# Second attention of a two-layer block: another order of its work on five engines, bias and mask summed on GpSimd one head ahead

## The chip, the cores and the metric

One core of a Trainium2 chip. The time is the device time of one execution in microseconds, all data on the device. TensorE (PE in the profile; its weight loads are PEld), VectorE (DVE), ScalarE (ACT) and GpSimd (POOL) each run their own instruction stream; SyncE (SP) issues the transfers. The streams meet only at semaphores: a wait stops its engine's whole stream.

## The reference, cut to what matters

Two layers on x (8 blocks of 128 rows, 512 columns): attention and a mixture of experts, then a second attention and a gated feed-forward part with packed weights. The second attention, with 32 heads of 128, is the one in question:

```python
xn = rmsnorm(layernorm(x)) * ln_weight
h_q, h_k, h_v = xn @ w_q.T, ctx @ w_k.T, ctx @ w_v.T          # 32 heads of 128
score = einsum('bqhd,bkhd->bhqk', h_q, h_k) + position_bias   # bias per head, the same for all 8 blocks
score = where(mask, score, -inf)                              # mask per block, the same for all heads
p = where(mask, softmax(score), 0)
x = layernorm(x) + einsum('bhqk,bkhd->bqhd', p, h_v) @ w_out.T
```

## The kernel before, in words

The order of every engine's work is written out by hand, with a counting semaphore for each kind of step. Keys and values of all heads are computed early in the program and lie in HBM (k1_d, v1_d). The second attention runs over 16 pairs of heads (`pair(i, par)`: pair 0, a loop over two pairs, three last ones). Within a pair, j is the head and f the half of the 8 blocks: four blocks of 128 x 128 scores fill one PSUM bank.

Products in fp32 precision are made of three fp32r products (`product`, lines 319 to 321): each operand is split into a high part, copied by ScalarE (`high`, `q_highs`, `q_diff_highs`, `ot1_evac`), and a rest, subtracted by GpSimd or VectorE (`low`, `q_lows`, `q_diff_lows`, `ot1_lo`).

For each head and half:

- TensorE: `scores` (L2119); ScalarE then VectorE make p; `p_transposes` (L347); `values` (L2171); its result, split in two (o_t1), goes into `outs`, the output products of the pair before (two tiles of 512 columns for each half, six instructions a tile).
- VectorE: `sums`: score plus bias (L1717), plus mask (L1720), negated maximum (L1722), a floor on it (L1725). Then `inverse` of the sum of exps, `ot1_lo` (L1787), `add_o` (L1771, the output product onto x), `pair_sums`.
- ScalarE: `pt1_evac` (L1215, transposed p out of PSUM), `exps` (L1161, four Exp of 128 x 128 with a per-row bias and an accumulated sum), `ot1_evac` (L1221).
- GpSimd: `normalised` (L833, p times the inverse).

The queries of a pair come from seven products (`queries`, s = 0 to 6; a scheme with seven products instead of eight for a 2 x 2 block product), each 128 weights by 512 columns in six instructions, whose results VectorE adds up (`pair_sums`, and `q_copy` on ScalarE for s = 0). Their weight operands are sums and differences that GpSimd makes (`q_diffs`, `q_diff_lows`). Queries of pair i + 1 run among the work of pair i, and the softmax works one head ahead of the transposes.

p1, bank 2 + f, sm1 and p_t1 have one half each for f = 0 and 1, used by every head in turn. So exps of the next head's half f wait until the transposes have read it:

```python
act.wait_ge(pt1_mm, 2 * n + f - 1)
```

The raw weight blocks (two w_out, two w_q for a pair) pass through four slots (`raw`); SP loads them, the k and v of the head two further on and its bias in one queue, in program order, each behind the wait for its buffer. Before the loop, `xs_sums`, `xb_lows` and `xs_lows` prepare the activations' operands of the seven products while TensorE computes values of the last heads (`fill`).

## Time and profile before

| | us |
|---|---|
| median of three runs | 1786.53 (1785.95 to 1786.82) |
| the profiled execution | 1786.16 |
| its span | 1784.4 |
| PE busy | 1673.4 (94%) |
| DVE busy | 1296.4 (73%) |
| ACT busy | 730.1 (41%) |
| POOL busy | 744.1 (42%) |

An instruction's row gives its start from the span's beginning and its duration; the square bracket is the idle time of its engine just before it and what ended that. The granted clock is TensorE's, as a share of its full speed. L followed by a number is a line of the kernel; a line can be that of a helper (L311 is `low`, L307 `high`, L303 `load`).

### The profile page before, as it was taken

How to read it: one execution, taken by the hardware profiler on the slowest of the kernel's cores; microseconds unless marked ns; L12 is line 12 of the kernel's file. 1: busy time of each engine (PE TensorE's matmuls, PEld its weight loads, DVE VectorE, ACT ScalarE, POOL GpSimd, SP SyncE). 2: the span in 40 equal slices, each digit the busy share in tenths (PEclk: the TensorE clock that was granted, in tenths of full speed). 3: DMA queues.
4: the chain of work that ended last, by engine and by line, in shares of the span. 5: the costliest groups of instructions: out<-in, count | busy, mean ns of one | idle time of the engine just before them, and what ended most of it. 6: DMA issues, size and time to landing. Idle time of an engine off the chain costs nothing.

```text
span 1784.4 us, 27434 instructions
## 1 busy us (share of the span) xinstructions
PE 1673.4 (94%) x8424; PEld 1387.3 (78%) x8424; DVE 1296.4 (73%) x2290; ACT 730.1 (41%) x1864; POOL 744.1 (42%) x591
## 2 busy tenths in 40 slices
PE   7999999999999999999999978898888889889998
PEld 5777888888888888888878767777777777768887
DVE  7769667668878777877844766677677677787675
ACT  4233222424544454544553544444444444443221
POOL 3345444445445544544523535344443434322221
PEclk9999999999999999999999999999999999999999
DMA  4455555451211210210113233232232322313331
GB/s 146 122 167 178 196 199 153 148 152 50 66 42 35 71 48 28 66 59 18 53 54 101 76 102 106 74 116 94 83 116 73 104 87 103 109 49 106 106 106 48
DMA packets 121897, 169.98 MB, mean 95 GB/s; under 512 B 9440, under 2 KB 62944, under 8 KB 121824
## 3 DMA queue, kind: packets, MB, share of 16 engines
q1 hardware_dynamic: 112480, 164.66, 28.4%
q10 hardware_dynamic: 9344, 4.40, 0.9%
q8 instruction: 39, 0.64, 0.1%
q14 instruction: 34, 0.28, 0.1%
HBM read 124.99 MB, written 44.04 MB: 95 GB/s over the span
## 4 chain that ended last, share of the span: by engine, by line
PE 62%; issue 16%; DVE 11%; POOL 7%; DMA 2%; ACT 1%; SPq 1%; POOLq 0%; DVEq 0%; ACTq 0%
PE bank L319 18%; PE bank L321 17%; PE bank L320 17%; PE bank L347 4%; PE bank L1914 3%; POOL p L833 2%; PE bank L2171 2%; DMA raw<-l_q_dram 1%; DVE w_o L311 1%; PE bank L2119 1%; POOL w_o L311 1%; POOL ws L822 1%; POOL wop L444 1%; DVE raw L1343 1%; DVE sm L1720 1%
## 5 line engine op out<-in xcount | busy, mean ns | idle before, releaser
L319 PE MATMUL bank<-w_o,o_t 128*128 128x512 f32 x512 | 212.6, 415 | 16.7 <-POOL w_o L311 15.1
L444 POOL TENSOR_TENSOR wop<-raw,wop 128x1024 fp32r<-128x1024 f32 x60 | 145.7, 2434 | 194.5 <-ACT wop L908 194.5
L321 PE MATMUL bank<-w_o,o_t 128*128 128x512 f32 x512 | 201.2, 393 | 0.0
L320 PE MATMUL bank<-w_o,o_t 128*128 128x512 f32 x512 | 199.7, 390 | 0.0
L833 POOL TENSOR_TENSOR p<-p,inv 128x512 f32<-128x512 f32 x64 | 66.7, 1043 | 266.5 <-DVE inv L1734 266.5
L1161 ACT ACTIVATE p<-sm,nmx 128x128 f32<-128x128 f32 x256 | 99.6, 390 | 155.4 <-DVE nmx L1725 155.4
L758 POOL TENSOR_TENSOR q_sq<-q_raw 128x512 f32<-128x512 f32 x64 | 71.2, 1112 | 166.1 <-ACT q_raw L921 166.1
L319 PEld LDWEIGHTS bank<-w_o,o_t 128*128 128x128 f32 x512 | 96.2, 188 | 37.3 <-issue 18.5
L319 PE MATMUL bank<-wop,cb 128*128 128x512 f32 x280 | 113.9, 407 | 11.2 <-DVE wop L1389 5.7
L908 ACT ACTIVATE wop<-raw 128x1024 fp32r<-128x1024 f32 x62 | 64.7, 1059 | 145.9 <-PE bank L321 140.1
L989 ACT ACTIVATE p_t<-bank 128x512 fp32r<-128x512 f32 x64 | 38.3, 599 | 201.5 <-PE bank L347 201.5
L319 PE MATMUL bank<-cb,xn_t 128*128 (+1 forms) x288 | 118.7, 412 | 0.0
L321 PEld LDWEIGHTS bank<-w_o,o_t 128*128 128x128 f32 x512 | 96.0, 188 | 22.7
L1019 ACT ACTIVATE p<-sm,sc 128x128 f32<-128x128 f32 x256 | 99.7, 391 | 33.9 <-DVE sc L1403 33.9
L321 PE MATMUL bank<-cb,xn_t 128*128 (+1 forms) x288 | 113.1, 393 | 0.0
L320 PE MATMUL bank<-cb,xn_t 128*128 (+1 forms) x288 | 112.3, 390 | 0.0
L320 PE MATMUL bank<-wop,cb 128*128 128x512 f32 x280 | 111.8, 399 | 0.0
L321 PE MATMUL bank<-wop,cb 128*128 128x512 f32 x280 | 111.8, 399 | 0.0
L320 PEld LDWEIGHTS bank<-w_o,o_t 128*128 128x128 f32 x512 | 96.7, 189 | 17.0
L2171 PE MATMUL bank<-p_t,v 128*128 128x128 f32 x512 | 71.8, 284 | 33.5 <-DVE o_t L1787 33.5
L2171 PEld LDWEIGHTS bank<-p_t,v 128*128 128x128 f32 x512 | 64.0, 196 | 45.2 <-issue 44.9
L1401 DVE TENSOR_TENSOR sm<-bank,m 128x512 f32<-128x512 f32 x64 | 44.2, 691 | 73.7 <-PE bank L1914 73.6
(259 smaller groups left out, 4754.1 us busy)
## 6 DMA issues: line engine op xcount, KB each, us to landing
v_d<-stg SPq DMA_DIRECT2D x64, 256.0 KB, 2.5
k_d<-stg SPq DMA_DIRECT2D x64, 256.0 KB, 2.1
raw<-l_q_dram SPq DMA_DIRECT2D x64, 256.0 KB, 3.4
raw<-l_o_dram SPq DMA_DIRECT2D x64, 256.0 KB, 3.5
k_t<-k_d SPq DMA_DIRECT2D x32, 512.0 KB, 4.9
v<-v_d SPq DMA_DIRECT2D x32, 512.0 KB, 3.3
raw<-l_k_dram SPq DMA_DIRECT2D x19, 512.0 KB, 4.5
pk<-f_p_dram SPq DMA_DIRECT2D x33, 256.0 KB, 3.7
```

What stands on the lines that cost most here:

```text
L319: pe.matmul(dst, lh, rh, start=(first and k == 0), stop=False)
L320: pe.matmul(dst, lh, rl, start=False, stop=False)
L321: last = pe.matmul(dst, ll, rh, start=False, stop=(final and k == n - 1))
L347: last = pe.transpose(bank[:, dst, k * P:(k + 1) * P], src[:, k * P:(k + 1) * P], ident[:, :])
L444: eng.tensor_tensor(wop[:, g % RING, 1], raw_block(W_OPERAND[g % STEPS]), wop[:, g % RING, 0].bitcast(F32), ALU.subtract).then_inc(op_low, 1)
L758: pool.tensor_tensor(q_sq[:, :], q_raw[:, b % 2, :], q_raw[:, b % 2, :], ALU.mult).then_inc(q_squared, 1)
L833: pool.tensor_tensor(p1[:, f], p1[:, f], over(inv1[:, f], P), ALU.mult).then_inc(p1_norm, 1)
L908: act.activation(wop[:, g % RING, 0], raw_block(W_OPERAND[s]), ACT.Copy).then_inc(op_high, 1)
L1019: e = act.activation(p0[:, h, :], sm0[:, h, :], ACT.Exp, bias=sc0[:, 5, h:h + 1], accum_out=sc0[:, 6, h:h + 1])
L1161: e = act.activation(p1[:, f, b, :], sm1[:, f, b, :], ACT.Exp, bias=nmx1[:, f, b:b + 1], accum_out=sum1[:, f, b:b + 1])
L1914: mm = pe.matmul(bank[:, 4, h * P:(h + 1) * P], q_t[:, h * P:(h + 1) * P], rhs, start=True, stop=True)
L2171: mm = pe.matmul(bank[:, 5, b * P:(b + 1) * P], v1[:, j, 4 * f + b, :], p_t1[:, f, b * P:(b + 1) * P], start=True, stop=True)
```

## The change

- Bias and mask of a head are summed on GpSimd into a new tile bm, one head ahead (`bias_mask`); VectorE's `sums` adds bm to the scores in PSUM and no longer adds the mask.
- The normalisation of p moves from GpSimd to ScalarE: four Identity activations with a per-row scale for each half.
- `xs_lows` moves from GpSimd to VectorE, and `q_diff_lows` is split into two instructions.
- The raw weights of a pair come in the order w_out, w_out, w_q, w_q, all loaded at its start; GpSimd makes the rests of both w_out blocks in the first half of the pair.
- VectorE's, ScalarE's and TensorE's orders within a pair change: `ot1_lo` of half 0 and `inverse` ahead of the query sums, `exps` and one `normalised` ahead of `pt1_evac(1)`, query 2 ahead of the transposes of half 1, query 6 ahead of the second output tiles of the second head.
- Before pair 0, five query products run ahead of the first scores instead of three.

```diff
+        bm = at("bm", [P, 2, 4, P], R + 108 * KB)
...
         def l1_items(i, j):
             if isinstance(i, int) and i >= H // 2 - 2:
-                return [(l1e_c, 0, 2 * (i - (H // 2 - 2)) + j, "o")]
-            return [(l1_c, i, 1, "q0"), (l1_c, i, 2, "q1"), (l1_c, i, 3, "o")] if j else [(l1_c, i, 0, "o")]
+                return [] if j else [(l1e_c, 0, 2 * (i - (H // 2 - 2)) + k) for k in range(2)]
+            return [(l1_c, i, 2 * j + k) for k in range(2)]
...
-            return [(l1_c, i - 2, 1 + j) for j in range(2)]
+            return l1_items(i - 2, 1)
...
-                    for chunks, t, k, what in l1_items(i, j):
-                        src = row(l1_o, n) if what == "o" else row(l1_q, 2 * i + (4 if what == "q0" else 5))
-                        load(sp, chunks, t, k, src)
+                    if j == 0:
+                        for k, (chunks, t, c) in enumerate(l1_items(i, 0)):
+                            load(sp, chunks, t, c, row(l1_o, 2 * i + k))
+                        for k, (chunks, t, c) in enumerate(l1_items(i, 1)):
+                            load(sp, chunks, t, c, row(l1_q, 2 * i + 4 + k))
                     if not late:
                         sp.wait_ge(s1_mm, 2 * n + 2)
-                        sp.wait_ge(s1_biased, 2 * n + 2)
+                        sp.wait_ge(s1_step, 2 * n + 2)
                         sp.dma_start(b_sb[:, j, :], b_src).then_inc(bias_loaded[j], 16)
                         sp.wait_ge(pv1_mm, 2 * n + 2)
                         sp.dma_start(v1[:, j], v_src).then_inc(v1_loaded[j], 16)
...
-                pool.tensor_tensor(ws[:, 1], wd[:, :, :], ws[:, 0].bitcast(F32), ALU.subtract).then_inc(ws_low, 1)
...
-            def normalised(i, j, f):
                 k = 4 * i + 2 * j + f
-                pool.wait_ge(p1_inv, 2 * k + 2)
-                pool.tensor_tensor(p1[:, f], p1[:, f], over(inv1[:, f], P), ALU.mult).then_inc(p1_norm, 1)
...
+                for k in (0, 2):
+                    pool.tensor_tensor(ws[:, 1, k:k + 2], wd[:, k:k + 2, :], ws[:, 0, k:k + 2].bitcast(F32), ALU.subtract).then_inc(ws_low, 1)
+            def bias_mask(i, j, f):
                 k = 4 * i + 2 * j + f
+                if f == 0:
+                    pool.wait_ge(bias_loaded[j], 16 * i + 16)
+                if not (isinstance(i, int) and i + j == 0):
+                    pool.wait_ge(s1_biased, k - 1)
+                pool.tensor_tensor(bm[:, f], m1[:, 4 * f:4 * f + 4, :], repeat(b_sb[:, j, :], 4), ALU.add).then_inc(s1_step, 1)
...
             pool.wait_ge(f0_mm, NB)
             q_diffs(0)
             q_lows(0, 0)
-            xs_lows(0)
             q_diff_lows(0)
-            for p in range(1, 4):
-                xs_lows(p)
             q_diffs(1)
             q_lows(1, 1)
-            normalised(0, 0, 0)
-            normalised(0, 0, 1)
+            pool.wait_ge(gate_step, 5)
+            bias_mask(0, 0, 0)
+            bias_mask(0, 0, 1)
             q_diff_lows(1)
+            bias_mask(0, 1, 0)
+            bias_mask(0, 1, 1)
...
+                if not late:
+                    bias_mask(i + 1, 0, 0)
+                    bias_mask(i + 1, 0, 1)
+                for k, (chunks, t, c) in enumerate(l1_items(i, 0)):
+                    low(pool, chunks, t, c, w_o1[:, par, k, 1, :], w_o1[:, par, k, 0, :])
+                if l1_items(i, 1):
+                    q_diffs(i + 2)
+                if not late:
+                    bias_mask(i + 1, 1, 0)
+                    bias_mask(i + 1, 1, 1)
+                if l1_items(i, 1):
+                    q_lows(i + 2, par)
+                    q_diff_lows(i + 2)
             pairs(pool, pair)
...
             def exps(i, j, f):
                 n = 2 * i + j
-                act.wait_ge(s1_floor, 2 * n + f + 1)
+                act.wait_ge(s1_floor, 2 * (2 * n + f) + 2)
...
+            def normalised(i, j, f):
+                k = 4 * i + 2 * j + f
+                act.wait_ge(p1_inv, 2 * k + 2)
+                for b in range(4):
+                    e = act.activation(p1[:, f, b, :], p1[:, f, b, :], ACT.Identity, scale=inv1[:, f, b:b + 1])
+                e.then_inc(p1_norm, 1)
...
             q_highs(1, 1)
             exps(0, 0, 0)
+            normalised(0, 0, 0)
             q_diff_highs(1)
             exps(0, 0, 1)
+            normalised(0, 0, 1)
...
+                    def o_highs():
+                        if not start:
+                            act.wait_ge(x1_ready, NB * i)
+                        for k, (chunks, t, c) in enumerate(l1_items(i, 0)):
+                            high(act, chunks, t, c, w_o1[:, par, k, 0, :])
...
                     pt1_evac(0)
-                    if late:
-                        weights()
+                    if late and j == 0:
+                        o_highs()
                     if more:
                         exps(i + j, 1 - j, 0)
                     ot1_evac(0)
                     if not late and j == 0:
                         q_copy(i + 1)
-                    pt1_evac(1)
                     if more:
                         exps(i + j, 1 - j, 1)
+                        normalised(i + j, 1 - j, 0)
+                    pt1_evac(1)
+                    if not late and j == 0:
+                        o_highs()
+                    if j == 1 and l1_items(i, 1):
+                        q_highs(i + 2, par)
+                    if more:
+                        normalised(i + j, 1 - j, 1)
                     ot1_evac(1)
-                    if not late:
-                        weights()
+                    if j == 1 and l1_items(i, 1):
+                        q_diff_highs(i + 2)
             pairs(act, pair)
...
             ln2_scales(1)
             weighted(2)
             xs_sums(0)
             xb_lows(0)
             weighted(3)
             weighted(4)
+            xs_lows(0)
             xs_sums(1)
             xb_lows(1)
             weighted(5)
             weighted(6)
             weighted(7)
+            xs_lows(1)
             xs_sums(2)
             xb_lows(2)
             xs_sums(3)
             xb_lows(3)
+            xs_lows(2)
+            xs_lows(3)
...
             def sums(i, j, f):
                 k = 4 * i + 2 * j + f
                 dve.wait_ge(s1_mm, k + 1)
-                if f == 0:
-                    dve.wait_ge(bias_loaded[j], 16 * i + 16)
+                dve.wait_ge(s1_step, k + 1)
                 if not (isinstance(i, int) and i + j == 0):
                     dve.wait_ge(p1_exp, k - 1)
-                dve.tensor_tensor(sm1[:, f], bank[:, 2 + f, :].rearrange("p (b n) -> p b n", b=4), repeat(b_sb[:, j, :], 4),
-                                  ALU.add).then_inc(s1_biased, 1)
+                dve.tensor_tensor(sm1[:, f], bank[:, 2 + f, :].rearrange("p (b n) -> p b n", b=4), bm[:, f], ALU.add).then_inc(s1_biased, 1)
                 dve.wait_ge(s1_biased, k + 1)
-                dve.tensor_tensor(sm1[:, f], sm1[:, f], m1[:, 4 * f:4 * f + 4, :], ALU.add).then_inc(s1_step, 1)
-                dve.wait_ge(s1_step, 2 * k + 1)
-                dve.tensor_reduce(nmx1[:, f], sm1[:, f], AX.X, ALU.max, negate=True).then_inc(s1_step, 1)
-                dve.wait_ge(s1_step, 2 * k + 2)
+                dve.tensor_reduce(nmx1[:, f], sm1[:, f], AX.X, ALU.max, negate=True).then_inc(s1_floor, 1)
+                dve.wait_ge(s1_floor, 2 * k + 1)
                 dve.tensor_scalar(nmx1[:, f], nmx1[:, f], -MAX_FLOOR, None, ALU.min).then_inc(s1_floor, 1)
...
-            for s in (1, 2, 3):
+            for s in (1, 2, 3, 4):
                 pair_sums(0, s)
             sums(0, 0, 0)
-            pair_sums(0, 4)
             pair_sums(0, 5)
+            pair_sums(0, 6)
+            inverse(0, 0, 0)
             sums(0, 0, 1)
-            pair_sums(0, 6)
-            for f in range(2):
-                inverse(0, 0, f)
+            inverse(0, 0, 1)
...
+                    def adds(f):
                         if not start:
                             for b in range(4 * j + 2 * f, 4 * j + 2 * f + 2):
                                 add_o(i - 1, b, 6 + b % 2)
...
+                    if more:
+                        sums(i + j, 1 - j, 0)
+                    adds(0)
+                    if more:
+                        sums(i + j, 1 - j, 1)
+                    ot1_lo(i, j, 0, par)
+                    if more:
+                        inverse(i + j, 1 - j, 0)
+                    else:
+                        scale(0, 0, True)
+                        scale(0, 1, True)
+                    if not late:
+                        for s in (5, 6) if j else (1, 2):
+                            pair_sums(i + 1, s)
                     if more:
                         inverse(i + j, 1 - j, 1)
+                    adds(1)
                     ot1_lo(i, j, 1, par)
-                    if not late:
-                        for s in (6,) if j else (2, 3, 4):
-                            pair_sums(i + 1, s)
+                    if not late and j == 0:
+                        pair_sums(i + 1, 3)
+                        pair_sums(i + 1, 4)
...
-            for s in range(3):
+            for s in range(5):
                 queries(0, 0, s)
             scores(0, 0, 0)
-            for s in range(3, 6):
-                queries(0, 0, s)
+            queries(0, 0, 5)
+            queries(0, 0, 6)
             scores(0, 0, 1)
-            queries(0, 0, 6)
...
-                    for s in () if late else (5,) if j else (0, 1):
+                    for s in () if late else (5,) if j else (0, 1, 2):
                         queries(i + 1, 1 - par, s)
                     p_transposes(1)
+                    if not late and j == 1:
+                        queries(i + 1, 1 - par, 6)
                     outs(1)
                     if not more:
                         pe.wait_ge(s1_biased, 2 * H)
                         half_outs((2, 3))
                     values(1)
-                    for s in () if late else (6,) if j else (2, 3, 4):
+                    for s in () if late or j else (3, 4):
                         queries(i + 1, 1 - par, s)
```

## Rows read from the trace of the kernel before

**Rows 1.** Stretches: length; busy us (instructions) of PE, PEld, DVE, ACT, POOL; granted clock, DMA share, GB/s.
```profile
1076.00:1556.00 480.00, 427.59 (x2380) 356.85 (x2380) 340.14 (x602) 204.82 (x641) 199.30 (x176) 1.00 0.28 94
1600.00:1784.00 184.00, 178.15 (x786) 146.37 (x784) 127.53 (x224) 47.29 (x80) 41.81 (x31) 1.00 0.27 89
```

**Rows 2.** TensorE's waits, 1076 to 1556: line, releaser, us in total, times, longest.
```profile
PE bank L2171 <- DVE o_t L1787: 24.8, 28, 1.1
PE bank L319 <- POOL w_o L311: 15.1, 13, 1.2
PE bank L2119 <- DVE q_t L1765: 12.7, 14, 1.0
```

**Rows 3.** Timeline of TensorE, first scores of pairs 1 and 15: start, us, instruction, idle before.
```profile
1076.15 0.59 PE L2119 MATMUL bank<-k_t,q_t 128*128 128x128 f32 x3 [0.98 <-DVE q_t L1765]
...
1556.19 0.49 PE L2119 MATMUL bank<-k_t,q_t 128*128 128x128 f32 x2 [0.78 <-DVE q_t L1765]
```

**Rows 4.** Timeline inside a steady pair: TensorE's pieces in order, and VectorE behind scores.
```profile
1266.29 1.05 PE L2119 MATMUL bank<-k_t,q_t 128*128 128x128 f32 x8
1267.17 0.60 PE L347 MATMUL bank<-ident,p 128*128 128x128 f32 x4
1267.53 0.48 PE L319 MATMUL bank<-w_o,o_t 128*128 128x512 f32 x1
...
1270.39 1.05 PE L2119 MATMUL bank<-k_t,q_t 128*128 128x128 f32 x8
1271.28 1.06 PE L2171 MATMUL bank<-p_t,v 128*128 128x128 f32 x8
1272.09 0.48 PE L319 MATMUL bank<-xs,ws 128*128 128x512 f32 x1
...
1273.55 0.60 PE L347 MATMUL bank<-ident,p 128*128 128x128 f32 x4
...
1267.56 0.69 DVE L1717 TENSOR_TENSOR sm<-bank,b_sb 128x512 f32<-128x512 f32 x1 [0.29 <-PE bank L2119]
```

**Rows 5.** Groups by line and shape: busy us, mean ns, idle before; then timeline rows.
```profile
L1720 DVE TENSOR_TENSOR sm<-sm,m 128x512 f32<-128x512 f32 x64 | 53.8, 840 | 2.2
L1725 DVE TENSOR_SCALAR nmx<-nmx 128x4 f32<-128x4 f32 x64 | 35.3, 551 | 2.2
L1161 ACT ACTIVATE p<-sm,nmx 128x128 f32<-128x128 f32 x256 | 99.6, 390 | 155.4 <-DVE nmx L1725 155.4
L833 POOL TENSOR_TENSOR p<-p,inv 128x512 f32<-128x512 f32 x64 | 66.7, 1043 | 266.5 <-DVE inv L1734 266.5
L1109 ACT ACTIVATE x<-x,nmr,rs 128x512 f32<-128x512 f32 x8 | 5.9, 803 | 0.0
L1215 ACT ACTIVATE p_t<-bank 128x512 f32<-128x512 f32 x64 | 38.3, 598 | 118.0 <-PE bank L347 118.0
...
1030.43 1.51 ACT L1109 ACTIVATE x<-x,nmr,rs 128x512 f32<-128x512 f32 x2
...
1283.95 2.86 POOL L822 TENSOR_TENSOR ws<-wd,ws 128x1024 fp32r<-128x1024 f32 x1
1285.29 1.54 DVE L1725 TENSOR_SCALAR nmx<-nmx 128x4 f32<-128x4 f32 x1
```

**Rows 6.** Pair 0: timeline of TensorE at values, and a stretch as in rows 1.
```profile
1054.29 2.05 PE L2171 MATMUL bank<-p_t,v 128*128 128x128 f32 x8 [4.79 <-DVE o_t L1787]
...
1054.00:1058.00 4.00, 3.71 (x13) 3.35 (x14) 1.58 (x6) 2.36 (x9) 1.46 (x2) 0.50 0.16 25
```

**Rows 7.** Timeline ahead of the second attention: VectorE, then TensorE.
```profile
1006.29 2.05 DVE L1625 TENSOR_TENSOR xw<-xnr,lnw 128x512 f32<-128x512 f32 x1 [1.45 <-ACT xnr L1104]
1012.75 1.12 PE L347 MATMUL bank<-ident,xw 128*128 128x128 f32 x4 [3.70 <-DVE xw L1625]
```

**Rows 8.** Timeline at the last pair: SP's issues and ScalarE's copy of a w_o block.
```profile
1554.41 0.91 SPq L303 DMA_DIRECT2D raw<-l_o_dram  x2
1558.76 0.63 ACT L307 ACTIVATE w_o<-raw 128x512 fp32r<-128x512 f32 x1 [0.34 <-DMA raw<-l_o_dram]
```

More of the change, by code:

```diff
@@ L1797, in pair @@
                             unpack(0, k, True)
-                    for f in range(2):
-                        if more:
-                            sums(i + j, 1 - j, f)
-                        if f == 1:
-                            ot1_lo(i, j, 0, par)
-                            if more:
-                                inverse(i + j, 1 - j, 0)
-                            else:
-                                scale(0, 0, True)
-                                scale(0, 1, True)
+                    def adds(f):
                         if not start:
@@ L2214, in _ @@
             last = H // 2 - 1
-            wait_low(pe, *o_weight(last, 1))
+            wait_low(pe, *l1_items(last, 0)[1])
             for b in range(NB):
```

52 lines of the change are left out of this document (9 added, 43 removed).

## Prediction

> **What bounds the kernel now.** I read the stretches first, then TensorE's waits, then the timeline of one pair. The stretches say where time can be had: behind the second attention TensorE is busy for 178 of 184 us, so nothing moves there; in the 480 us of the second attention from the second pair on (i = 1 to 14) it is busy 427.6 us, at a granted clock of 1.00 (its 2.4 GHz level), with VectorE, ScalarE and GpSimd at 340, 205 and 199 us [rows 1]. So no engine is the bound there; TensorE is stopped by order and latency. Its waits have three names: the values product on VectorE's rest of o_t (24.8 us), the output product on GpSimd's w_o rest (15.1 us), the scores on the last q_t sum (12.7 us) [rows 2]. They add up to 52.6 us, 3.76 a pair. Pair 1 begins at 1076.15 and pair 15 at 1556.19 [rows 3]: 480.04 / 14 = 34.29 us a pair.
>
> What a pair would take without them I add from starts that follow each other without a wait [rows 4]: scores 0.88, transposes 0.36, two output tiles 2.86, values 0.81, a query product (six instructions) behind values 1.46; another one right behind it takes 1.40, as the second output tile of two does (2.86 - 1.46). A pair has four of each of the first four (19.6) and seven query products, before and after. In the new order they stand in runs of three, two, one and one: 4.26 + 2.86 + 1.46 + 1.46 = 10.0. Sum 29.7. The other bound is 34.29 - 3.76 = 30.5, the idle time alone taken out. I take 29.8, nearer the starts, which hold no restart.
>
> **The change, part by part, in a steady pair.** Times are from TensorE's first scores of a pair. First head: scores 0, transposes 0.9, outs 1.25, scores 4.1, values 5.0, queries 0 to 2 5.8, transposes 10.0, outs 10.4, values 13.2, queries 3 and 4 14.0. Second head: scores 16.9, transposes 17.8, outs 18.1, scores 21.0, values 21.9, query 5 22.7, transposes 24.2, query 6 24.5, outs 26.0, values 28.7.
>
> *VectorE.* Each sums() loses the mask addition (64 x 0.840 = 53.8 us) and keeps one addition out of PSUM (0.69, starting 1.27 behind the scores [rows 4]). Its short floor operation has a mean of 551 ns, and 1.54 us where a GpSimd pass that began before it ran on [rows 5]. ot1_lo(0) now stands ahead of the additions of pair_sums: ready at 7.7 and needed at 13.2, so the 24.8 us of waits at values go as far as o_t is their cause. The last q_t sum ends near 27.5, two us ahead of the next pair: its 12.7 us go. The additions of output tiles that move back by a step free banks that are wanted a half head later: nothing.
>
> *GpSimd.* It gives up 64 normalisations and gets 64 bias-plus-mask additions of the same shape: 1.04 us each [rows 5], no gain and no loss. Each waits for its bias block and for VectorE's addition two halves back, and VectorE's addition waits for it. The first of a pair starts near 8, when the bias block has landed; behind it GpSimd queues the w_o rests, the weight differences and their rests, none of them due before 31. The sums that it feeds come at 18 and, for the second head, in the next pair: some 10 us of slack each. The w_o rests move from the pair's last entry to its first half, done near 17 and wanted 15 us later: the 15.1 us go. The weight loads follow: SP issues both w_o and both q blocks at the start of a pair, ahead of k_t, bias and v; k_t of the next pair is then issued at about 3, needed at 16.9; the bias block is issued near 3.5 and the sum that it feeds needed near 18. Landings of some 4 us (4.35 in [rows 8]) leave both covered.
>
> *ScalarE.* It takes 64 x 4 scaled copies of 128 x 128. No such row exists. From below: an Exp of that size with one pointer takes 390 ns [rows 5], of which about 0.09 overlaps with the next (two 803 ns copies take 1.51 [rows 5]), so 0.30 apart and 1.2 us a call. From above: 0.80 each, the 128 x 512 copy with two pointers [rows 5], 3.2 us a call. Four times the size is farther away, so I take 1.2. By the Trainium skill (ScalarE: Activation LUTs, What ACT_TABLE_LOAD costs: 186 ns plus 0.833 ns an element, 93 for each pointer, 93 overlapping), my estimate would be 1.17 a call and the same sum.
>
> ScalarE has room (204.8 of 480 us busy [rows 1]), but its order is where something is left. The copy of the transposed half p_t(1) now stands behind exps of the next head's half 1 and behind the normalisation of its half 0. Those exps write the very half of p that the transposes at 10.0 read, so they wait for them (the wait on pt1_mm). Before, p_t(1) was copied straight behind its transposes. The chain from the start of these transposes to the values product is now 0.64 (transposes seen by ScalarE) + 4 x 0.39 (exps with accumulator reads) + 1.2 + 0.60 (copy [rows 5]) + 0.15 to 0.2 to TensorE = 4.2 us. TensorE has 0.36 + 2.86 = 3.2 of work to put in between in the first head: it waits 0.95. In the second head query 6 moved in between: 0.36 + 1.46 + 2.8 = 4.6, and it just doesn't wait. So a pair takes 29.8 + 0.95 = 30.7, and 14 pairs give 14 x (34.29 - 30.7) = 50.3 us. With 0.39 apart instead of 0.30 the wait is 1.3; with 0.80 it is 2.9 and the second head waits 1.6 too.
>
> *Ahead of the steady pairs.* The four xs rests go to VectorE (128 x 1024 each, at least twice 0.69, so 1.3 to 1.4 us). GpSimd's difference passes now fall where its xs rests did; VectorE's two-input operations there were held, one of them to 2.05 us, and TensorE stood 3.70 us [rows 7]. The one xs rest ahead of the fifth and sixth weighted tile makes that stand about 1.2 us longer (bounds: 0.3 shorter, 1.5 longer). In pair 0 there are no output products: nothing hides the chain of 4.2 us, so the values at its first half 1 still wait 3.8 (4.79 before, and the granted clock was 0.50, 1.2 GHz, behind it [rows 6]) and those of the second head 2.8. I walk it through with these numbers: first values at 1047.7 (p_t(0) now waits behind the exps and normalisation of half 1), 0.8 and 5.0 for them and three queries (the third waits for q_copy) to the transposes at 1053.5, 4.2 to values at 1057.7, 5.9 at the lower clock to the second head's scores at 1063.6, 6.4 to the end of query 6 at 1070.0, 2.8 of wait and 0.8 of values: pair 1 at 1073.6 instead of 1076.15 [rows 3], -2.5, the 1.2 included. The five queries ahead of the first scores cost nothing by themselves: VectorE's sums before were no earlier. Bounds: -7.5 if the clock stays up, +2 if both gaps cost as before.
>
> *Last pair.* Its two w_o blocks are issued only behind the v block, which waits for values of pair 14. These now end when pair 15 begins, no longer some 2 us ahead of it; the blocks landed 4.35 us behind their issue, and ScalarE already waited 0.34 for one [rows 8]. In pair 15 both copies stand ahead of the exps, which then begin at 5.5 instead of 3; p_t(1) ends at 11.0 and values start at 11.2 instead of 9.0: +2.2 (bounds 0 and 3).
>
> **Sum.** -50.3 - 2.5 + 2.2 = -50.6, on the profiled execution's 1786.16 us (span 1784.4 and 1.76 around it): 1735.6. That execution is 0.4 below the median of the runs shown, so 1736.
>
> **The rivals.**
> 1. *All waits go* (chance 0.13): exps hide better than I count, or the copies are under 0.2 us apart. For it: all else has slack. Against it: the wait on the transposes stands in the code. 14 x (34.29 - 29.8) = 62.9 instead of 50.3: 1723.
> 2. *ScalarE's copies cost more, or VectorE's floor operation is held by GpSimd* (0.19). [Rows 5] give 0.80 as the upper end. At 0.5 apart the first head waits 1.75 and the second 0.4: 14 x 1.2 more, 1753. The new addition on GpSimd starts just when VectorE's ends, so it will meet the floor operation often, for up to 0.4 us (the rest of 1.04 when the reduction of 0.69 is over), in the second head where only 0.4 is spare: up to 6 us, 1742. The Trainium skill (SBUF - State Buffer, Who interferes with whom) has the pair of ports that both share as an exclusive lock, held for a whole instruction. By that rule each such meeting blocks fully; the trace agrees: the floor operation of 1.54 us began at 1285.29 and ended at 1286.83, the GpSimd pass at 1286.81 [rows 5].
> 3. *Slower* (0.04): one gap instead of four. If p_t(1) came not 0.95 but 4.8 us late in each pair, the gap would be that of pair 0, behind which the clock was granted at 0.50 (1.2 GHz) and values took 2.05 [rows 6] instead of 1.06 [rows 4]. At that ratio values and the two query products behind it take 3.5 us more: 29.8 + 4.8 + 3.5 = 38.1 a pair, +53, so 1839. It decides from a p_t(1) that is 4.5 us late (34.29 - 29.8). That needs a normalisation of 4.7 us, above the upper end of 3.2.
> 4. *No change* (0.03): the gain is given back in the first and last pair and by a wait of another name, such as the bias load behind four weight blocks in SP's queue. It has some 10 us of slack, so a landing of over 14 us (4.35 in [rows 8]) would be needed.
>
> My forecast has 0.61. Its own range is 1728 to 1745. The range of 8 in 10 goes to rival 1 below and to the middle of rival 2 above: 1719 to 1757. The chance of being faster by over 0.2% (3.6 us, about what a measurement of this kernel can tell from no change) is 0.93, within it 0.03, slower 0.04.
>
> **What would show it.** In the profile after: none of the three waits of [rows 2] from w_o or the last q_t sum; one wait of about 1 us per pair, at values of the first head's half 1, ended by ScalarE's copy of p_t (L1215 before) and no longer by VectorE; pairs 30.7 us apart; ScalarE's copies near 390 ns; GpSimd's bias additions near 1.04; VectorE's mask line gone; a stop at values in pair 15. I am wrong if the pairs keep over 33 us, if the copies take over 0.6, or if the granted clock falls inside the steady pairs.

## Result, and the profile after

The changed kernel takes 1732.42 us (median of 4 runs, 1731.29 to 1734.2), against 1786.3 (4 runs) for the kernel before it beside it: a ratio of 0.9699, 95% interval 0.9682 to 0.9716. It is 54 us faster; the forecast was 1736. The profiled execution took 1734.2 us, its span 1732.1.

A stretch of the changed kernel, from pair 1 to the start of pair 15 (columns as in [rows 1]), and the view of TensorE's waits from 1076 to 1505:

```profile
1076.00:1501.40 425.40, 415.83 (x2366) 356.71 (x2365) 293.24 (x544) 262.19 (x864) 204.21 (x190) 1.00 0.31 106
```

```profile
PE bank L2184 <- ACT p_t L1216: 9.6, 14, 0.7
```

Where [rows 2] had three names and 52.6 us, one name is left: the values product on ScalarE's copy of the transposes, once a pair. The granted clock is 1.00, as in [rows 1]. The timeline of TensorE shows where the rest of the time lies (start, duration, instruction, idle time before it):

```profile
1012.26 1.12 PE L348 MATMUL bank<-ident,xw 128*128 128x128 f32 x4 [4.29 <-DVE xw L1628]
...
1045.79 2.05 PE L2184 MATMUL bank<-p_t,v 128*128 128x128 f32 x8 [4.08 <-ACT p_t L1216]
...
1053.31 0.60 PE L348 MATMUL bank<-ident,p 128*128 128x128 f32 x4
...
1057.35 1.74 PE L2184 MATMUL bank<-p_t,v 128*128 128x128 f32 x8 [3.44 <-ACT p_t L1216]
...
1071.34 2.04 PE L2184 MATMUL bank<-p_t,v 128*128 128x128 f32 x8 [2.05 <-ACT p_t L1216]
1073.16 1.85 PE L2133 MATMUL bank<-k_t,q_t 128*128 128x128 f32 x8
...
1104.47 0.39 PE L2133 MATMUL bank<-k_t,q_t 128*128 128x128 f32 x2
...
1301.71 1.16 PE L2184 MATMUL bank<-p_t,v 128*128 128x128 f32 x8 [0.68 <-ACT p_t L1216]
...
1501.40 0.83 PE L2133 MATMUL bank<-k_t,q_t 128*128 128x128 f32 x6
...
1513.36 1.16 PE L2184 MATMUL bank<-p_t,v 128*128 128x128 f32 x8 [2.70 <-ACT p_t L1216]
```

L2133 is the first scores product of a pair: pair 1 starts at 1073.16 (1076.15 in [rows 3]), pair 2 at 1104.47, pair 15 at 1501.40 (1556.19). The steady pairs 2 to 14 take (1501.40 - 1104.47) / 13 = 30.53 us each; all fourteen take 428.24 us, where before they took 480.04. So the 52.3 us that the span lost are -51.8 in the steady pairs, -3.0 ahead of them and +2.5 from pair 15 on. Of the -3.0, 0.8 is there already at the first transposes of xw (996.93 against 997.70), ahead of the xs rests and of pair 0; in the profiles of the runs below they start anywhere from 993.8 to 997.2.

ScalarE's timeline in the same pair says why the values at 1301.71 wait. The transposes before them began at 1297.66:

```profile
1298.36 0.40 ACT L1153 ACTIVATE p<-sm,nmx 128x128 f32<-128x128 f32 x1 [2.54 <-PE bank L348]
...
1299.91 1.27 ACT L1160 ACTIVATE p<-p,inv 128x128 f32<-128x128 f32 x4
1301.08 0.58 ACT L1216 ACTIVATE p_t<-bank 128x512 f32<-128x512 f32 x1
1301.56 1.14 ACT L308 ACTIVATE w_o<-raw 128x512 fp32r<-128x512 f32 x2
```

Exponentials from 1298.36 (released by the transposes), the normalisation from 1299.91, and only then the copy that the values need. It ends at 1301.66, and 0.05 us later TensorE runs.

The groups of the operations that were added or shortened (busy us, mean ns, idle before):

```profile
L1160 ACT ACTIVATE p<-p,inv 128x128 f32<-128x128 f32 x256 | 81.2, 390 | 1.9 <-DVE inv L1743 1.9
L830 POOL TENSOR_TENSOR bm<-m,b_sb 128x512 f32<-128x512 f32 x64 | 81.8, 1290 | 100.1 <-DMA b_sb<-bias_dram 68.1 <-DVE sm L1729 31.7
L1734 DVE TENSOR_SCALAR nmx<-nmx 128x4 f32<-128x4 f32 x64 | 29.7, 465 | 2.2
```

### The profile page after: what moved, and what is told of

Same layout as the page of the kernel before. It is cut to its first block, busy times and chain, and to the rows that moved or that the text cites. A ratio compares the mean times of both kernels' runs of the same rounds, so it can differ in the third digit from the quotient of the medians.

```text
span 1732.1 us, 27666 instructions
## 1 busy us (share of the span) xinstructions
PE 1663.3 (96%) x8424; PEld 1389.8 (80%) x8424; DVE 1246.4 (72%) x2230; ACT 797.4 (46%) x2120; POOL 742.0 (43%) x603
## 4 chain that ended last, share of the span: by engine, by line
PE 80%; DVE 8%; ACT 4%; issue 4%; POOL 2%; DMA 1%; SPq 0%; DVEq 0%; ACTq 0%; POOLq 0%
PE bank L320 22%; PE bank L322 22%; PE bank L321 22%; PE bank L348 5%; PE bank L2184 4%; PE bank L1928 3%; PE bank L2133 3%; ACT p L1153 1%; DVE w_o L312 1%; ACT p L1160 1%; POOL wop L445 1%; DVE raw L1346 1%; DVE st L354 1%; DMA raw<-l_k_dram 1%; DVE k_raw L1435 1%
## 5 line engine op out<-in xcount | busy, mean ns | idle before, releaser
L830 POOL TENSOR_TENSOR bm<-m,b_sb 128x512 f32<-128x512 f32 x64 | 81.8, 1290 | 100.1 <-DMA b_sb<-bias_dram 68.1
L320 PE MATMUL bank<-wop,cb 128*128 128x512 f32 x280 | 113.3, 405 | 11.5 <-DVE wop L1392 5.6
L1780 DVE TENSOR_TENSOR x<-bank,x 128x512 f32<-128x512 f32 x128 | 87.3, 688 | 20.8 <-PE bank L322 17.8
L1366 DVE TENSOR_TENSOR stg<-bank,p1t 128x512 f32<-128x512 f32 x96 | 65.7, 688 | 38.1 <-PE bank L322 36.7
```

Of the source, the lines that this page charges most:

```text
L320: pe.matmul(dst, lh, rh, start=(first and k == 0), stop=False)
L830: pool.tensor_tensor(bm[:, f], m1[:, 4 * f:4 * f + 4, :], repeat(b_sb[:, j, :], 4), ALU.add).then_inc(s1_step, 1)
L1366: dve.tensor_tensor(dst, acc, q if s == 6 else p, ALU.add).then_inc(su_dve, 1)
L1780: dve.tensor_tensor(x[:, b, :], bank[:, src, :], x[:, b, :], ALU.add).then_inc(x1_ready, 1)
```

## Experiments

The change does two kinds of things: it reorders the queues of all engines, and it moves two operations of the steady pairs (the sum of bias and mask to GpSimd, the normalisation to ScalarE). The move of the four xs rests to VectorE, ahead of pair 0, and the split of `q_diff_lows` count as part of the order below: every run in the new order has both, and neither was undone by itself. The theory behind the forecast is that the order earns the time and that the moves earn nothing. The rival is that the moves earn it, above all VectorE's lost addition. Each kernel below was timed in five rounds beside the kernel before; ratios are to that kernel, with 95% intervals. All of them keep the whole computation.

**1. The copy ahead of the exponentials.** In ScalarE's body of a pair, one line moves up:

```diff
                         q_copy(i + 1)
+                    pt1_evac(1)
                     if more:
                         exps(i + j, 1 - j, 1)
                         normalised(i + j, 1 - j, 0)
-                    pt1_evac(1)
```

> ScalarE's copy of the second half's transposes stands ahead of the second half's exponentials and of the first half's normalisation again; nothing else is changed. Theory (the order of the queues sets the time, and the one wait that is left stands at the values of the first head's second half, behind those eight activations): the wait of 0.68 us in every steady pair goes, a pair takes 29.8 to 29.9 us instead of 30.53, the three waits of pair 0 (2.05, 3.44 and 2.05) and the 2.70 of the last pair shrink to under 1 each; 14 x 0.7 + 5 + 1.5 = 16 us less than the changed kernel, 1713 to 1720 us. Rival (VectorE's shorter chain earned the gain, the wait is covered or comes back elsewhere): within 3 us of the changed kernel, 1730 to 1735, with another wait of 0.7 us a pair, for instance at the transposes that now get their normalisation later.

Measured: 1714.29 us (1712.75 to 1716.12), 0.9593 (0.9578 to 0.9607), 18 us below the changed kernel. In the timeline of a steady pair the transposes start at 1284.97; ScalarE's copy and TensorE's values then follow, and the last two rows are first scores of pairs 2 and 15:

```profile
1285.61 0.60 ACT L1216 ACTIVATE p_t<-bank 128x512 f32<-128x512 f32 x1 [2.48 <-PE bank L348]
...
1287.64 1.27 ACT L1160 ACTIVATE p<-p,inv 128x128 f32<-128x128 f32 x4
...
1288.18 1.05 PE L2184 MATMUL bank<-p_t,v 128*128 128x128 f32 x8
...
1097.70 0.39 PE L2133 MATMUL bank<-k_t,q_t 128*128 128x128 f32 x2
...
1481.81 0.39 PE L2133 MATMUL bank<-k_t,q_t 128*128 128x128 f32 x2
```

The copy starts 0.64 us behind the start of the transposes instead of 3.42, and the values follow TensorE's own work without a wait. A pair takes (1481.81 - 1097.70) / 13 = 29.55 us, 0.98 less than in the changed kernel. The wait is thus worth more than the 0.68 that stands beside it: values start 4.05 us behind the transposes there and 3.21 here (0.84), and from values to the next scores the restarted TensorE takes 3.77 instead of 3.63 (0.14). Pair 0 did not go as expected: its first wait stays at 4.08 us (the expectation's 2.05 is the duration in that row, not the wait), the second falls from 3.44 to 0.69, the third goes, but scores now wait 2.3 and 1.3 us for the queries' sums on VectorE.

**2. VectorE adds twice again.** All sums on GpSimd go (one call of them is shown); the new order and the normalisation on ScalarE stay:

```diff
-                dve.wait_ge(s1_step, k + 1)
+                if f == 0:
+                    dve.wait_ge(bias_loaded[j], 16 * i + 16)
...
-                dve.tensor_tensor(sm1[:, f], bank[:, 2 + f, :].rearrange("p (b n) -> p b n", b=4), bm[:, f], ALU.add).then_inc(s1_biased, 1)
+                dve.tensor_tensor(sm1[:, f], bank[:, 2 + f, :].rearrange("p (b n) -> p b n", b=4), repeat(b_sb[:, j, :], 4), ALU.add).then_inc(s1_biased, 1)
                 dve.wait_ge(s1_biased, k + 1)
+                dve.tensor_tensor(sm1[:, f], sm1[:, f], m1[:, 4 * f:4 * f + 4, :], ALU.add).then_inc(s1_step, 1)
+                dve.wait_ge(s1_step, k + 1)
...
-                    bias_mask(i + 1, 0, 0)
-                    bias_mask(i + 1, 0, 1)
```

> VectorE adds bias and mask itself in two steps again, GpSimd's sums of bias and mask are gone; the new order and the normalisation on ScalarE stay. Theory (order): VectorE has 28% of its time to spare and the steps behind it have 2 us of cover, so that 0.7 us more in each half's chain moves the time by 0 to 3 us: 1732 to 1736. Rival (the shorter chain of VectorE earned the gain): 32 heads x 2 halves x 0.7 us come back, most of them on the path: 1755 to 1777 us.

Measured: 1733.28 us (1732.47 to 1737.19), 0.9705 (0.9688 to 0.9722): the time of the changed kernel. The groups of VectorE, 1080 to 1480:

```profile
L1712 DVE TENSOR_TENSOR sm<-sm,m 128x512 f32<-128x512 f32 x52 | 47.2, 907 | 1.8
L1717 DVE TENSOR_SCALAR nmx<-nmx 128x4 f32<-128x4 f32 x52 | 11.9, 229 | 1.8
```

The mask addition is back at 907 ns a half, the floor operation falls from 443 to 229 ns, and nothing of it reaches the end. TensorE's wait is the same as in the changed kernel over this stretch (8.9 us, 13 times in both). So VectorE's shorter chain earned nothing here.

**3. The normalisation back on GpSimd.** Its four copies leave ScalarE's queue, and one multiplication a half stands behind the two sums of bias and mask; the sums stay on GpSimd:

```diff
                     bias_mask(i + 1, 0, 0)
                     bias_mask(i + 1, 0, 1)
+                normalised(i, 1, 0)
+                normalised(i, 1, 1)
...
                     bias_mask(i + 1, 1, 0)
                     bias_mask(i + 1, 1, 1)
+                    normalised(i + 1, 0, 0)
+                    normalised(i + 1, 0, 1)
```

> The normalisation is back on GpSimd, one multiplication a half, placed behind the two sums of bias and mask of the same half pair; the sums stay on GpSimd and the order of the other queues stays. Theory: ScalarE's queue is shorter by 1.2 us ahead of the copy that TensorE waits for, so the steady wait of 0.68 us goes: 7 to 14 us less than the changed kernel, 1718 to 1726, as long as GpSimd (0.8 us a half, in a queue that is 43% busy) is not late with the normalised halves. Rival (the move of the normalisation to ScalarE earned part of the gain, because GpSimd's queue held it up): transposes wait on GpSimd in every head, 0.5 to 2 us a pair, 1740 to 1765 us.

Measured: 1719.16 us (1717.24 to 1720.82), 0.9619 (0.9603 to 0.9635). The steady wait is gone, a pair takes 29.55 us as in run 1. The multiplication takes 1.04 us a half, not the 0.8 of the expectation. What it loses against run 1 lies mainly in pair 0, where GpSimd has both jobs: from the first scores of pair 0 to those of pair 1 it takes 35.3 us against 31.5. (By the profiles, another 2.0 us lie ahead of all that differs between the two runs, and 2.3 come back from pair 15 on.) The timeline of GpSimd, ScalarE and TensorE in pair 0:

```profile
1043.36 2.52 POOL L821 TENSOR_TENSOR ws<-wd,ws 128x512 fp32r<-128x512 f32 x2
1045.84 3.71 POOL L835 TENSOR_TENSOR bm<-m,b_sb 128x512 f32<-128x512 f32 x3
...
1049.62 0.40 ACT L1164 ACTIVATE p<-sm,nmx 128x128 f32<-128x128 f32 x1 [7.27 <-DVE nmx L1733]
...
1051.65 0.58 ACT L1127 ACTIVATE q_p<-bank 128x512 f32<-128x512 f32 x1
...
1052.37 0.77 PE L320 MATMUL bank<-xs,ws 128*128 128x512 f32 x1 [6.01 <-ACT q_p L1127]
```

The sums for the second head (L835) stand behind a normalisation and the weights' rests, so that VectorE has them late, the exponentials wait 7.27 us, the copy of the first query product stands behind these, and TensorE stands 6.01 us.

**4. The order alone.** Runs 2 and 3 together: VectorE adds twice, GpSimd normalises, as in the kernel before.

> Both assignments as before the change: VectorE adds twice, GpSimd normalises; only the new order of the queues and of TensorE is kept. Theory: the order alone earns at least nine tenths of the 54 us: 1718 to 1738. Rival (the assignments earned it): at least half of the gain is lost, 1757 to 1785 us.

Measured: 1713.54 us (1710.43 to 1715.45), 0.9593 (0.9579 to 0.9608). The order alone gives 74 us, more than the whole change: below even the time that was expected of it, since the 1.2 us of normalisation are out of ScalarE's chain too, which by run 3 is enough to end the steady wait. From 1076 to 1500 TensorE's waits hold one row, 1.5 us at the last pair's values. The first scores of pairs 2 and 15, and a stretch of the steady pairs:

```profile
1095.01 1.06 PE L2116 MATMUL bank<-k_t,q_t 128*128 128x128 f32 x8
...
1479.11 1.06 PE L2116 MATMUL bank<-k_t,q_t 128*128 128x128 f32 x8
```

```profile
1080.00:1480.00 400.00, 400.00 (x2305) 347.94 (x2304) 320.24 (x583) 192.44 (x619) 191.01 (x186) 1.00 0.31 108
```

A pair takes (1479.11 - 1095.01) / 13 = 29.55 us, and TensorE is busy in all 400 us: from here on its own work is the bound.

**5. Query 6 late.** One step of TensorE's order is undone, with VectorE's sum of that product:

```diff
                     p_transposes(1)
-                    if not late and j == 1:
-                        queries(i + 1, 1 - par, 6)
                     outs(1)
...
                     values(1)
-                    for s in () if late or j else (3, 4):
+                    for s in () if late else (6,) if j else (3, 4):
```

> Of the changed kernel's order one step is undone: the last query product of a pair stands behind the values of the second head again, and VectorE's sum of it behind the second half's low part. Theory: TensorE has then only 3.1 us of work between the second head's second transposes and its values, against a chain of 4.2 us on ScalarE, so the second head gets the wait that now only the first head has, 0.7 to 1.0 us a pair, and the scores of the next pair wait for the query's sum as well, 0.5 to 1.5 us: 14 x 1.2 to 2.5 = 17 to 35 us more than the changed kernel, 1749 to 1767. Rival (the place of one product does not matter, since the sum of all work is the same): within 4 us, 1730 to 1737.

Measured: 1771.23 us (1769.42 to 1775.04), 0.9918 (0.9902 to 0.9934), 39 us above the changed kernel, more than expected. TensorE's waits, 1080 to 1480:

```profile
PE bank L2133 <- DVE q_t L1774: 16.6, 12, 1.5
PE bank L2184 <- ACT p_t L1216: 16.4, 24, 0.7
```

Both named waits came: values now wait in both heads (24 times in 12 pairs), and the scores wait up to 1.5 us for the query's sum. Undoing the place of this one product gives back 39 of the 54 us. Such steps, undone one at a time, do not add up to the gain: run 6 gives back more than all of it.

**6. VectorE's queue in the old order.** Within the pairs; all else as changed:

```diff
-                    def adds(f):
+                    for f in range(2):
+                        if more:
+                            sums(i + j, 1 - j, f)
+                        if f == 1:
+                            ot1_lo(i, j, 0, par)
+                            if more:
+                                inverse(i + j, 1 - j, 0)
...
                         if not start:
                             for b in range(4 * j + 2 * f, 4 * j + 2 * f + 2):
                                 add_o(i - 1, b, 6 + b % 2)
...
-                    if more:
-                        sums(i + j, 1 - j, 0)
-                    adds(0)
-                    if more:
-                        sums(i + j, 1 - j, 1)
-                    ot1_lo(i, j, 0, par)
-                    if more:
-                        inverse(i + j, 1 - j, 0)
...
-                    if not late:
-                        for s in (5, 6) if j else (1, 2):
-                            pair_sums(i + 1, s)
+                        if f == 0 and not late:
+                            pair_sums(i + 1, 5 if j else 1)
                     if more:
                         inverse(i + j, 1 - j, 1)
-                    adds(1)
                     ot1_lo(i, j, 1, par)
-                    if not late and j == 0:
-                        pair_sums(i + 1, 3)
-                        pair_sums(i + 1, 4)
+                    if not late:
+                        for s in (6,) if j else (2, 3, 4):
+                            pair_sums(i + 1, s)
```

> The changed kernel with VectorE's queue alone back in the order before: of each half the scores' sum, then the residual's additions, then a query's sum, and only then the second half. Everything else, the assignments and the other four queues, is as changed. Theory: the second half's scores are summed only when the first half's additions and a query's sum are done, which ask for work that TensorE now does later than before; exponentials and low parts come late in both heads, 2 to 4 us a pair: 1760 to 1790. Rival (TensorE's own order earned the gain, VectorE has time to spare): within 10 us of the changed kernel, 1727 to 1743.

Measured: 1889.11 us (1885.79 to 1891.35), 1.0571 (1.0552 to 1.059): 157 us above the changed kernel and 103 above the one before. The direction was expected, the size was not. TensorE's waits, 1080 to 1480, then the scores behind the second of them, and the stretches around these and of the whole:

```profile
PE bank L2178 <- ACT p_t L1216: 36.6, 19, 2.1
PE bank L2127 <- DVE q_t L1774: 27.2, 10, 2.8
PE bank L320 <- DVE q_r L1758: 14.7, 10, 1.5
```

```profile
1285.68 2.07 PE L2127 MATMUL bank<-k_t,q_t 128*128 128x128 f32 x8 [2.73 <-DVE q_t L1774]
```

```profile
1285.00:1288.00 3.00, 2.32 (x11) 2.33 (x12) 0.75 (x2) 0.16 (x1) 2.49 (x2) 0.50 1.01 354
...
1080.00:1480.00 400.00, 323.68 (x1673) 271.53 (x1674) 202.18 (x377) 183.26 (x599) 145.30 (x137) 0.92 0.24 81
```

A pair takes 1326.70 - 1285.68 = 41.0 us, 10.5 more than in the changed kernel. The waits named are 8.1 of a pair (1.75, 1.47, 2.13 and some 2.7). Behind the longest the granted clock is 0.50, the 1.2 GHz level, and scores take 2.07 us instead of 1.06; over the 400 us it is 0.92. So these gaps cost their length and a slow restart.

**7 and 8. Each move alone, in the old order.** Starting from the kernel before, run 7 moves only the sum of bias and mask to GpSimd, run 8 only the normalisation to ScalarE. GpSimd's body for run 7:

```diff
                         if len(l1_items(i, j)) == 1:
                             if more:
                                 normalised(i + j, 1 - j, 1)
+                        if not late:
+                            bias_mask(i + 1, j, 0)
+                            bias_mask(i + 1, j, 1)
```

(and the same behind the other call of the second normalisation), and in ScalarE's body for run 8:

```diff
                         exps(i + j, 1 - j, 1)
+                        normalised(i + j, 1 - j, 0)
                     ot1_evac(1)
+                    if more:
+                        normalised(i + j, 1 - j, 1)
```

> The kernel before, in its own order, with the sums of bias and mask on GpSimd alone (one head ahead, behind the two normalisations of each head), so that VectorE adds once. Theory (order): VectorE's chain is 0.6 us shorter a half, of which at most the waits for VectorE's low parts can profit (24.8 us in 14 pairs), while the low parts of the output weights come 2.6 us later on GpSimd in every pair; from 20 us less to 25 us more than before, 1766 to 1812. Rival (the assignment earned the gain of the whole change): 1732 to 1750.

> The kernel before, in its own order, with the normalisation alone moved to ScalarE (four scaled copies a half, behind the second half's exponentials and behind the second half's output copy); VectorE adds twice as before. Theory (order): GpSimd has 1.6 us less a head ahead of the low parts of the output weights, so that the wait for them (15.1 us in the 14 pairs of before) goes, the waits for VectorE's low parts (24.8) and for the query's sums (12.7) stay, and ScalarE's queue, 2.4 us a head longer, brings the copies of the output up to 1.2 us later: from 20 us less than before to 20 us more, 1766 to 1806. Rival (this assignment earned the gain, and the bias part only spoilt it): 1732 to 1755.

Measured: the bias part alone 1818.04 us (1815.01 to 1822.44), 1.0187 (1.0168 to 1.0206); the normalisation alone 1837.39 us (1837.08 to 1841.47), 1.0295 (1.0278 to 1.0311). Both are slower than before, by 32 and 51 us, each more than the theory's upper end. TensorE's waits, 1080 to 1480, of run 7 and of GpSimd's timeline in it the piece that ends one of them at 1296.8:

```profile
PE bank L320 <- POOL w_o L312: 36.1, 10, 3.7
PE bank L2136 <- DVE q_t L1782: 10.2, 11, 1.0
PE bank L2188 <- DVE o_t L1804: 4.2, 11, 0.4
```

```profile
1290.97 2.50 POOL L843 TENSOR_TENSOR bm<-m,b_sb 128x512 f32<-128x512 f32 x2
1293.43 1.27 POOL L312 TENSOR_TENSOR wa<-raw,wa 128x512 fp32r<-128x512 f32 x1
...
1295.34 1.26 POOL L312 TENSOR_TENSOR w_o<-raw,w_o 128x512 fp32r<-128x512 f32 x1
```

The wait for o_t falls to 0.4 us, once a pair (24.8 us in all in [rows 2]); VectorE's shorter chain fits that, though the longer stop ahead of it also gives VectorE time. But the two sums, 2.5 us, stand ahead of the low part of w_o in GpSimd's queue, and that wait goes from 1.2 to 3.6 us. One wait was exchanged for a longer one, and behind the wait of 3.54 us that ends at 1296.83 the granted clock is 0.50:

```profile
1296.80:1300.00 3.20, 3.17 (x8) 2.53 (x9) 0.21 (x1) 0.00 (x0) 2.12 (x1) 0.50 0.00 0
```

Run 8, TensorE's waits, 1080 to 1480, and the pieces of ScalarE and GpSimd ahead of a wait for w_o that ends at 1311.4:

```profile
PE bank L319 <- POOL w_o L311: 23.5, 10, 2.6
PE bank L2170 <- DVE o_t L1786: 18.8, 21, 1.1
PE bank L2118 <- DVE q_t L1764: 17.0, 11, 1.7
```

```profile
1304.50 1.27 ACT L1155 ACTIVATE p<-p,inv 128x128 f32<-128x128 f32 x4
...
1306.15 1.26 ACT L1155 ACTIVATE p<-p,inv 128x128 f32<-128x128 f32 x4
1307.32 0.62 ACT L307 ACTIVATE wa<-raw 128x512 fp32r<-128x512 f32 x1
...
1308.01 1.28 POOL L311 TENSOR_TENSOR wa<-raw,wa 128x512 fp32r<-128x512 f32 x1 [11.61 <-ACT wa L307]
...
1309.94 1.25 POOL L311 TENSOR_TENSOR w_o<-raw,w_o 128x512 fp32r<-128x512 f32 x1
```

Here the theory had the wait for w_o go, because GpSimd is freed. It grew to 2.35 us on average instead: ScalarE splits off the high part of the weights only behind both normalisations (2.5 us), and GpSimd stands idle 11.61 us until it may take the low part. So here the wait hangs on ScalarE and not on GpSimd's time. In both runs the granted clock is 0.96 from 1080 to 1480. Each move stands at one place of the old order in these runs; other places, and both moves together in the old order, were not run.

**9. The order alone, with three more moves.** To the kernel of run 4 are added: the copy of run 1; the last pair's output weights on ScalarE behind that copy instead of ahead of the exponentials; VectorE's first xs low part behind `weighted(5)`:

```diff
-                    if late and j == 0:
-                        o_highs()
...
-                    if not late and j == 0:
+                    if j == 0:
                         o_highs()
...
             weighted(4)
-            xs_lows(0)
             xs_sums(1)
             xb_lows(1)
             weighted(5)
+            xs_lows(0)
```

> The new order with both assignments as before (the run that left only the order took 1713.5 us, against 1732), and three moves: ScalarE's copy of the second half's transposes ahead of the second half's exponentials, the last pair's output weights behind that copy, and VectorE's first low part of the query's inputs one scaled block later. Theory (the waits that are left stand for ScalarE's queue): pair 0's waits of 2.17, 2.28 and 1.31 us and the last pair's 1.46 shrink, the prologue's 4.25 by about 1: 4 to 8 us less than the order alone, 1705 to 1710. Rival (pair 0 waits for the query's sums on VectorE as soon as the copy is early, as in the run that only moved the copy): within 2 us of 1713.5.

Measured: 1707.65 us (1707.01 to 1708.26), 0.9559 (0.9544 to 0.9574), the fastest. A stretch of the steady pairs, and TensorE's wait ahead of the second attention:

```profile
1080.00:1480.00 400.00, 400.00 (x2308) 348.02 (x2307) 316.94 (x584) 192.68 (x619) 195.32 (x185) 1.00 0.31 108
```

```profile
1010.07 0.78 PE L348 MATMUL bank<-ident,xw 128*128 128x128 f32 x4 [1.91 <-DVE xw L1606]
```

TensorE is busy for 400.00 of 400 us. The prologue's wait falls from 4.25 us (run 4) to 1.91.

**10. The same three moves on the changed kernel**, with both of its moved operations:

> The changed kernel with both of its assignments and the three moves of the best run so far: the copy of the second half's transposes ahead of the second half's exponentials, the last pair's output weights behind that copy, the first low part of the query's inputs one scaled block later. Theory (the assignments earn nothing and cost nothing as long as no queue makes TensorE wait): TensorE is busy all through the steady pairs, and the time is that of the best run, 1707.65, within 4 us: 1704 to 1712. Rival (the assignments free VectorE, which helps once the order is good): 1695 to 1703. Rival (they cost something by themselves, through ScalarE's eight more activations a head): 1713 to 1720.

Measured: 1709.74 us (1706.1 to 1711.1), 0.9568 (0.9552 to 0.9584). The intervals overlap with those of run 9. TensorE is busy for 400.00 us from 1080 to 1480 here too. Once no queue makes TensorE wait, it does not show who adds and who normalises.

Put together (us, medians; the old order is that of the kernel before):

| | neither moved | bias sum moved | normalisation moved | both |
|---|---|---|---|---|
| old order | 1786 | 1818 | 1837 | not run |
| order of the change | 1714 | 1719 | 1733 | 1732 |
| with the three moves | 1708 | not run | not run | 1710 |

## Why the prediction was right

*What bounds it.* Before, order and latency and no engine: run 4 keeps both operations where they were and gains 74 us by the order alone. In runs 1, 4, 9 and 10 TensorE is busy all through the steady pairs and is the bound itself. The 54 us come from the order; the moved operations earned nothing. Alone they cost 32 and 51 us in the old order, 5 and 20 in the new one, and nothing that shows once the copy stands early (run 10 beside run 9).

*Steady pairs.* 14 x (34.29 - 30.7) = 50.3 was forecast, 51.8 measured. (By its own terms 29.8 + 0.95 is 30.75, and the second head's values stand at 28.9, not 28.7; neither matters.) Both halves of the 30.7 hold: the pair without waits, 29.8, is 29.55 in runs 1, 3 and 4; the one wait, 0.95, costs 0.98 by run 1, at the named place, ended by the named copy. The chain from the transposes to the values was put at 4.2 us against 3.2 of TensorE's own work; it measures 4.05 against 3.21. The second head's values do not wait, and run 5 shows that query 6 is why.

*Scaled copies.* Taken at 0.39 us and 1.2 a call from the Exp of the same size, with 0.80 as the upper end; they measure 390 ns, and 1.17 (start to next start) to 1.27 a call. The estimate by the Trainium skill (ScalarE: Activation LUTs, What ACT_TABLE_LOAD costs), 1.17 a call, agrees.

*GpSimd.* The sum of bias and mask was put at 1.04 us and takes 1.29. The 0.25 were too little and cost nothing: the slack of some 10 us covers them (run 2 removes the sums and gains nothing).

*VectorE's floor operation*, the second half of rival 2, is held as that rival said: of its 64 calls 41 began while a GpSimd pass ran, and each of these ended 0.02 to 0.04 us behind that pass; the other 23 took 0.17 us. The rule of the Trainium skill that the rival named (SBUF - State Buffer, Who interferes with whom) is borne out by these numbers. The holds are even longer than the 0.4 us of the rival: the 28 that lasted took 0.81 us on average. The price, up to 6 us, is not borne out: run 2 removes the sums, the mean falls from 0.44 to 0.23, and the time stays. The exponentials ahead of the late copy wait for TensorE's transposes (2.54 us at 1298.36), not for VectorE.

*Rival 1* (all waits go, 1723) was not what happened: the copy stands behind exponentials that wait for the transposes, as the prediction read in the code. Run 1 puts the copy ahead of them and lands at 1714.

*Rival 3* (a gap that brings the clock down) did not occur in the steady pairs. Runs 6 and 7 are cases of it, with shorter gaps than the 4.8 us that the rival wanted: 2.13 and 2.73 with 1.2 us of work between them, and 3.54 alone.

*Pair 0 and the prologue.* -2.5 was forecast, -3.0 measured, and pair 1 starts at 1073.16 against 1073.6. That it comes so close is luck: errors of up to 1.7 us cancel. The stand ahead of the second attention was to grow by 1.2; it grew by 0.59 (3.70 to 4.29), and as it also began 1.1 earlier (1007.97 against 1009.05), TensorE goes on at 1012.26 instead of 1013.95. The xs rest on VectorE took 2.32 us there, not 1.3 to 1.4, but two operations of VectorE that had been long there became 2.0 shorter (2.05 to 0.95 and 1.66 to 0.72). First values come at 1045.79, not 1047.7. Then the walk lost this again: it counted a slow clock behind the second wait alone, but the first, 4.08 us, brought it too (values took 2.05 us, 0.66 granted from 1045.79 to 1053.31), so that values and three queries took 7.5 us instead of 5.8. The last wait was put at 2.8, where the prediction's own terms give 4.2 - 0.36 - 1.46 = 2.4; it measured 2.05, and the values behind it were slow again (1.82 us to the next scores, not 0.8). The waits at the second and third of these values, 3.44 and 2.05, do stand where they were put.

*Last pair.* +2.2 forecast, +2.5 measured, at the place and by the path that were named: ScalarE waits 2.38 and 0.92 us for the two w_o blocks, its exponentials begin 6.6 us into the pair (5.5 forecast), and values wait 2.70 us and start at 12.0 (11.2 forecast; 9.2 before).

Open: the earlier loads of the output weights were not undone by themselves, so what they earn apart from the other steps of the order is not measured; the same holds for the xs rests on VectorE and the split of `q_diff_lows`. Nor were the last pair's and the prologue's moves run one at a time.

## What to carry to other kernels

Before an operation is moved to an idler engine, write down what stands behind it in that engine's queue and who waits for that: here both moves made an idle engine's queue longer just ahead of something that TensorE wanted, and both cost time alone. Where no engine is the bound, the order is the lever; sort each queue by when TensorE asks, and put the short operation that releases TensorE ahead of the long ones that feed the next step. A wait's price is what the period loses when it goes, not the idle time beside it: 0.98 for 0.68 here, and in run 6, where the granted clock falls, 11.5 (41.0 against 29.55) for 8.1.

## What was not expected of the hardware

- Gaps of 2.1 and 2.7 us, with 1.2 us of work between them, brought the granted clock to 0.50 in each pair of run 6, and the scores behind them from 1.06 to 2.07 us; in run 7 a gap of 3.54 us was followed by 0.50; in the changed kernel one wait of 0.68 us a pair left it at 1.00.
- GpSimd's addition with a repeated operand takes 1.29 us for 128x512, as its subtraction of two full tiles does (1.29), its multiplication with one scale for each row of a block 1.04 for the same size.
- VectorE's 128x4 floor operation takes 0.17 us by itself, and whenever it began during a GpSimd pass it ended 0.02 to 0.04 us behind that pass. Its mean is 465 ns in the changed kernel and 229 in runs 2 and 4, but it was 551 in the kernel before, which has no sums on GpSimd [rows 5]: what counts is which pass it falls into.
